# A graph network on one core: dense stretches between the edge passes by halves of the nodes, and four partial sums instead of eight

### What does this kernel compute?

```
h = relu(layernorm(x)); x = x + segment_sum(h[src] * edge_weight, dst)
h = relu(layernorm(x))
gate = silu(edge_attr @ W1.T + b1) @ W2.T + b2
gate = gate + sum(emb[type[src]] * (emb[type[dst]] @ adaptW.T))
msg = gate * h[dst] * (cw(edge_weight) * mult[dst])
agg = segment_sum(msg, src) / clip(segment_sum(mult[dst], src), 1e-8)
x = x + layernorm(h + agg) * gamma + beta
h = relu(layernorm(x))
a = exp(e - segment_max(e, dst)[dst]) / its segment_sum over dst
x = x + elu(segment_sum(h[src] * a, dst))
h = relu(layernorm(x))
y1 = segment_sum(h[src] * edge_weight, dst); y2 = segment_sum(y1[src] * edge_weight, dst)
out = x + (h + y1 + y2) / 3
```

### What does the change do?

- The second pass uses four partial sums instead of eight. The first pass has four, not eight, to clear.
- After the first pass: the steps run by halves of 49 blocks; ScalarE squares the centred values and makes the bf16 copies; ReLU, the factor 1/std and the node's multiplier are one operation, and the plain ReLU of `h` moves to the next stretch.
- After the second pass: four sums are loaded in two halves each, all but the last of eight without a wait; VectorE adds, scales and adds to `h` by halves; ScalarE squares.
- After the third pass: the ELU is formed in fused operations by halves, and ScalarE squares.
- After the fourth pass: its sums were gathered in a dense layout of 48 columns, and the last table is sent straight from them in one transfer; the averaging moves ahead of the clearing of the sums in the last pass.
- The output is formed and stored in two halves.

The helpers `layernorm_relu`, `split`, `std`, `chain` and `table_out` stay as they were. Declarations of semaphores are left out of the diff.

```diff
 C0 = C + GE
 CS = C + 1
 CT = C + 2
-K = 8
+K = 4
 TRASH = NPAD
 NR = NPAD + P
 CLEARS = 24
...
         wmax = sb("wmax", [P, 1])
         warm = sb("warm", [C, 1])
         far = sb("far", [P, NBW])
+        rstd = sb("rstd", [P, NB])
         dots = sb("dots", [P, G, GE])
         adaptg = sb("adaptg", [P, G])
         pen = scratch[:, 0:GW]
...
             else:
                 link(nv.tensor_tensor(dst, dst, bc(r), ALU.mult))
                 link(nv.tensor_tensor(dst, dst, mul.unsqueeze(1).to_broadcast([P, NB, C]), ALU.mult))
+        halves = [slice(0, NB // 2), slice(NB // 2, NB)]
+        def spread(a, b):
+            return a[:, b].unsqueeze(2).to_broadcast([P, NB // 2, C])
+        def centre(link, nv, s_centred, src, dst):
+            s = stat[:, 0, :]
+            for b in halves:
+                link(nv.tensor_reduce(out=s[:, b], in_=src[:, b, :], axis=X_AXIS, op=ALU.add))
+                link(nv.tensor_scalar(s[:, b], s[:, b], 1.0 / C, None, ALU.mult))
+                nv.tensor_tensor(dst[:, b, :], src[:, b, :], spread(s, b), ALU.subtract).then_inc(s_centred, 1)
+        def variance(link, nv, s_squared, s_var, turn, squares):
+            v = stat[:, 1, :]
+            for r, b in enumerate(halves):
+                nv.wait_ge(s_squared, 2 * turn + r + 1)
+                link(nv.tensor_reduce(out=v[:, b], in_=squares[:, b, :], axis=X_AXIS, op=ALU.add))
+            nv.tensor_scalar(v, v, 1.0 / C, LN_EPS, ALU.mult, ALU.add).then_inc(s_var, 1)
+        def square(act, s_centred, s_squared, turn, dst, squares):
+            for r, b in enumerate(halves):
+                act.wait_ge(s_centred, 2 * turn + r + 1)
+                nc.scalar.activation(squares[:, b, :], dst[:, b, :], ACT.Square).then_inc(s_squared, 1)
         def split(link, to, x, left):
...
                                              start=False, stop=True).then_inc(s_closed, 1)
-        def light_pass(order, name, src_table, cols, weights):
+        def light_pass(order, name, src_table, cols, weights, total, before=None):
...
                 @block.vector
                 def _(dve):
+                    if before is not None:
+                        before(dve)
                     nv.memset(acc_flat, 0.0).then_inc(s_clear, 1)
                     nv.memset(psum_acc[:, :, 0:CS], 0.0).then_inc(s_clear, 1)
                     dve.wait_ge(s_clear, 2)
...
                     def keep(win, s_made):
                         k = dve.snap(before_dve, min_val=0, max_val=NB)
-                        block_acc = acc[:, ds(k, 1), 0:cols].rearrange("p b c -> p (b c)")
+                        block_acc = total[:, ds(k, 1), 0:cols].rearrange("p b c -> p (b c)")
                         dve.wait_ge(s_kept, win)
                         dve.wait_ge(s_picked, win + 1)
                         nv.tensor_tensor(block_acc, block_acc,
...
         first_pass("l0", table0, C, w)
+        hm = scratch[:, 0:NB * C].rearrange("p (b c) -> p b c", c=C)
+        left1 = acc[:, 0:NB, 0:C]
         with nc.Block() as block:
             @block.vector
             def _(dve):
                 link = chain(dve, "s_epi0_chain")
+                for b in halves:
+                    link(nv.tensor_tensor(nodes[:, b, :], nodes[:, b, :], acc[:, b, 0:C], ALU.add))
+                centre(link, nv, s_centred1, nodes[:, :, :], h[:, :, :])
+                variance(link, nv, s_squared1, s_var1, 0, hm)
+                link(nv.memset(table[:, NB:NBW, :, :], 0.0))
                 link(nv.tensor_tensor(adapt[:, G:], adapt[:, G:], cw[:, :], ALU.mult))
-                link(nv.memset(table[:, NB:NBW, :, :], 0.0))
-                link(nv.tensor_tensor(nodes[:, :, :], nodes[:, :, :], acc[:, 0:NB, 0:C], ALU.add))
-                layernorm_relu(link, nv, s_var1, s_std1, 0, nodes[:, :, :], h[:, :, :])
-                hm = scratch[:, 0:NB * C].rearrange("p (b c) -> p b c", c=C)
-                link(nv.tensor_tensor(hm, h[:, :, :], multc[:, :].unsqueeze(2).to_broadcast([P, NB, C]), ALU.mult))
-                left = acc[:, 0:NB, 0:C]
-                split(link, table[:, 0:NB, :, 0:C], hm, left)
-                split(link, table[:, 0:NB, :, C:C + 1], multc[:, :].unsqueeze(2), left[:, :, 0:1])
-                split(link, table[:, 0:NB, :, C + 1:CT], segmax[:, 0:NB].unsqueeze(2), left[:, :, 0:1])
+                dve.wait_ge(s_std1, 1)
+                link(nv.reciprocal(rstd[:, :], stat[:, 3, :]))
+                link(nv.tensor_tensor(stat[:, 2, :], rstd[:, :], multc[:, :], ALU.mult))
+                for b in halves:
+                    nv.scalar_tensor_tensor(out=hm[:, b, :], in0=h[:, b, :], scalar=0.0, in1=spread(stat[:, 2, :], b),
+                                            op0=ALU.max, op1=ALU.mult).then_inc(s_hm, 1)
+                for r, b in enumerate(halves):
+                    dve.wait_ge(s_high, r + 1)
+                    nv.tensor_tensor(left1[:, b, :], hm[:, b, :], table[:, b, 0, 0:C], ALU.subtract).then_inc(s_left, 1)
+                small = stat[:, 0, :].unsqueeze(2)
+                split(link, table[:, 0:NB, :, C:C + 1], multc[:, :].unsqueeze(2), small)
+                split(link, table[:, 0:NB, :, C + 1:CT], segmax[:, 0:NB].unsqueeze(2), small)
+                for r, b in enumerate(halves):
+                    dve.wait_ge(s_middle, r + 1)
+                    link(nv.tensor_tensor(table[:, b, 2, 0:C], left1[:, b, :], table[:, b, 1, 0:C], ALU.subtract))
             @block.scalar
             def _(act):
+                square(act, s_centred1, s_squared1, 0, h[:, :, :], hm)
                 std(act, s_var1, s_std1, 0)
+                for r, b in enumerate(halves):
+                    act.wait_ge(s_hm, r + 1)
+                    nc.scalar.copy(table[:, b, 0, 0:C], hm[:, b, :]).then_inc(s_high, 1)
+                for r, b in enumerate(halves):
+                    act.wait_ge(s_left, r + 1)
+                    nc.scalar.copy(table[:, b, 1, 0:C], left1[:, b, :]).then_inc(s_middle, 1)
...
                     pool.wait_ge(s_scat[c], 16 * T // K)
         n49 = NB * CS
-        copies = [tbl_flat[:, 0:n49], scratch[:, 0:n49]]
+        half49 = n49 // 2
         flat_acc = acc_flat[:, 0:n49]
+        def copy_room(c, r):
+            if c == 3:
+                return tbl_flat[:, n49:n49 + half49] if r == 0 else tbl_flat[:, 0:half49]
+            return (acc_flat, tbl_flat, scratch)[c][:, r * half49:(r + 1) * half49]
         t2 = tbl_flat[:, 0:n49].rearrange("p (b c) -> p b c", c=CS)
+        sq2 = scratch[:, 0:NB * C].rearrange("p (b c) -> p b c", c=C)
+        agg = acc[:, 0:NB, 0:C]
         with nc.Block() as block:
             @block.sync
             def _(sp):
-                sp.dma_start(flat_acc, sums[0][0:NPAD, :].rearrange("(p b) c -> p (b c)", p=P)).then_inc(s_sum[2], 16)
-                for c in range(1, K):
-                    if c >= 3:
-                        sp.wait_ge(s_used, c - 2)
-                    sp.dma_start(copies[c % 2], sums[c][0:NPAD, :].rearrange("(p b) c -> p (b c)", p=P)).then_inc(s_sum[c % 2], 16)
+                for r in range(2):
+                    for c in range(K):
+                        if c == 3 and r == 1:
+                            sp.wait_ge(s_used, 1)
+                        sp.dma_start(copy_room(c, r), sums[c][0:NPAD, :].rearrange("(p b) c -> p (b c)", p=P)[:, r * half49:(r + 1) * half49]).then_inc(s_sum[r][c], 16)
                 table_out(sp, s_t2, s_t2out, table2, tbl_flat[:, 0:n49])
             @block.vector
             def _(dve):
                 link = chain(dve, "s_epi1_chain")
+                for b in halves:
+                    link(nv.scalar_tensor_tensor(out=h[:, b, :], in0=h[:, b, :], scalar=0.0, in1=spread(rstd, b), op0=ALU.max, op1=ALU.mult))
                 link(nv.tensor_tensor(nodes[:, :, :], nodes[:, :, :], betab[:, :].unsqueeze(1).to_broadcast([P, NB, C]), ALU.add))
-                dve.wait_ge(s_sum[2], 16)
-                for c in range(1, K):
-                    dve.wait_ge(s_sum[c % 2], 16 * ((c + 1) // 2))
-                    nv.tensor_tensor(flat_acc, flat_acc, copies[c % 2], ALU.add).then_inc(s_used, 1)
-                    dve.wait_ge(s_used, c)
-                tot = stat[:, 0, :]
-                link(nv.tensor_scalar(tot, acc[:, 0:NB, C], 1e-8, None, ALU.max))
-                link(nv.reciprocal(stat[:, 1, :], tot))
-                link(nv.tensor_tensor(acc[:, 0:NB, 0:C], acc[:, 0:NB, 0:C], stat[:, 1, :].unsqueeze(2).to_broadcast([P, NB, C]), ALU.mult))
-                link(nv.tensor_tensor(h[:, :, :], h[:, :, :], acc[:, 0:NB, 0:C], ALU.add))
+                for r, b in enumerate(halves):
+                    part = flat_acc[:, r * half49:(r + 1) * half49]
+                    dve.wait_ge(s_sum[r][0], 16)
+                    for c in range(1, K):
+                        dve.wait_ge(s_sum[r][c], 16)
+                        nv.tensor_tensor(part, part, copy_room(c, r), ALU.add).then_inc(s_used, 1)
```

(123 more changed lines are left out.)

### Where does the old version spend its time?

How to read it: one execution, slowest core, us unless ns; L and a number is a source line. 1 busy time by engine, 2 the same in 40 slices (tenths; PEclk the granted TensorE clock), 3 DMA queues, 4 the chain that set the end, 5 groups by cost and what they waited for, 6 DMA issues and landing times. The chain is left out here.

```text
span 14611.4 us, 229268 instructions
## 1 busy us (share of the span) xinstructions
PE 6196.8 (42%) x41742; PEld 4830.5 (33%) x41743; DVE 4470.0 (31%) x18451; ACT 3889.5 (27%) x13481; POOL 9177.6 (63%) x8348
## 2 busy tenths in 40 slices
PE   4444444444555555542333333333333333333333
PEld 2222222223444444432333333233333333333333
DVE  5444444445444444443111111211111121111111
ACT  3444444442333333321111111111111111111111
POOL 5555555556888888874666666566666656666665
DMA  4333333334555555551111111111111111111111
GB/s 117 104 104 102 103 101 102 101 101 57 62 62 61 62 61 61 62 87 35 16 16 16 16 16 16 20 16 16 16 16 16 16 22 16 16 16 16 16 16 21
DMA packets 812412, 690.95 MB, mean 47 GB/s; under 512 B 418932, under 2 KB 671220, under 8 KB 810119
## 3 DMA queue, kind: packets, MB, share of 16 engines
q0 software_dynamic: 452736, 234.14, 14.8%
q1 hardware_dynamic: 357051, 450.30, 11.6%
q10 hardware_dynamic: 2588, 6.12, 0.1%
HBM read 572.77 MB, written 117.06 MB: 47 GB/s over the span
## 5 line engine op out<-in xcount | busy, mean ns | idle before, releaser
L708 POOL DMA_INDIRECT table<-table,idx x4992 | 4822.8, 966 | 3230.0 <-ACT idx L715 1704.7
L786 PE MATMUL psum_acc<-table 128*128 128x48 f32 (+1 forms) x12288 | 2951.1, 417 | 5142.0 <-DVE acc L748 2400.8
L786 PEld LDWEIGHTS psum_acc<-table 128*128 128x128 f32 x12288 | 2734.4, 328 | 5358.7 <-issue 5315.2
L1045 POOL DMA_INDIRECT sums<-rows,idx x1664 | 2621.0, 1575 | 592.8 <-issue 431.5
L476 POOL DMA_INDIRECT rows<-table,idx x1668 | 1673.1, 1003 | 1550.8 <-ACT idx L528 1015.9
L759 DVE TENSOR_TENSOR table<-iota,dstf 128x512 f32 x1536 | 1064.5, 693 | 3025.5 <-issue 2113.7
L715 ACT CAST idx<-srow 128x4 int32 (+1 forms) x1266 | 243.4, 193 | 6334.1 <-DVEq L767 4216.7
L748 DVE TENSOR_TENSOR acc<-acc,psum_acc x1539 | 312.3, 203 | 3467.4 <-remote 2411.0
L961 PE MATMUL psum_exp<-table,onet 128*128 x6144 | 431.4, 219 | 1368.9 <-DVE onet L880 1135.9
L676 PE MATMUL psum_acc<-parts,onehot 128*128 128x48 bf16 x6144 | 338.4, 215 | 1574.5 <-DVE onehot L619 1386.4
L728 ACT ACTIVATE table<-table,w 128x48 f32<-128x48 f32 x3328 | 840.9, 324 | 26.8 <-DMA table<-table,idx 16.8
(11 more groups left out here) (171 smaller groups left out, 7187.4 us busy)
## 6 DMA issues: line engine op xcount, KB each, us to landing
drow<-rows_dram SPq DMA_DIRECT2D x832, 128.0 KB
lrow<-in_logit_rows SPq DMA_DIRECT2D x416, 256.0 KB
table<-table,idx POOLq DMA_INDIRECT x4992
srcrow<-rows_dram SPq DMA_DIRECT2D x416, 128.0 KB
hid_dram<-hid SPq DMA_DIRECT2D x416, 96.0 KB
hid<-hid_dram SPq DMA_DIRECT2D x416, 96.0 KB
rows<-table,idx POOLq DMA_INDIRECT x1668
sums<-rows,idx POOLq DMA_INDIRECT x1664
```

Source lines behind the costliest of these rows:

```text
L708: pool.indirect_dma_start(out=ring[:, u, 0:cols], out_offset=None, in_=src_table, in_offset=bass.IndirectOffsetOnAxis(ap=idx[:, u:u + 1], ...
L786: last = nc.tensor.matmul(psum_acc[:, ds(win & 1, 1), 0:cols].rearrange("p r c -> p (r c)"), hot[:, j % 2, u, :], ring[:, j * G + u, 0:col ...
L1045: pool.indirect_dma_start(out=sums[c], out_offset=bass.IndirectOffsetOnAxis(ap=idx[:, slot:slot + 1], axis=0), in_=rows[:, slot, 0:CS], in ...
```

### How fast was the old version?

| what | value |
|---|---|
| median of three runs | 14637.14 us (14630.46 to 14647.33) |
| the profiled execution | 14613.11 us, span 14611.4 us |
| GpSimd busy | 9177.6 us (63%) |
| TensorE busy | 6196.8 us (42%) |
| VectorE busy | 4470.0 us (31%) |
| ScalarE busy | 3889.5 us (27%) |
| HBM read, written | 572.77 MB, 117.06 MB |

### What happened to the run time?

Run time went down by 0.51%.

The changed kernel takes 14560.56 us (median of 5 runs, 14554.23 to 14566.2) against 14635.55 us for the kernel before (5 runs, 14626.74 to 14647.33): 75.0 us less, ratio 0.9949 with a 95% interval of 0.9934 to 0.9963, which is 54 to 97 us. The forecast was 14563 us.

What follows compares the result with a forecast made beforehand. Five edge passes fill nearly all the time, GpSimd bounding the scatter pass; between passes VectorE works alone. Savings of 16, 34, 10, 8 and about 5 us sum to 73 us: 14563 us, range 14535 to 14670.

Steps and rivals of the forecast that it cites:

- After the first pass: Stretch after the first pass: squares, separate product, two casts and about 1 us around the root go, 16 us less.
- Before the third pass: Stretch before the third pass: scaled sum ends near 6574 instead of 6609, 34 us; two squares give another 10.
- the pace of the loads: Before the third pass: sum copies arrive 6.7 us each, four by about 6563; VectorE's six half additions end near 6568.
- The danger that didn't come: Scatter pass: landings over 7.5 us by 0.5 us per group of four cost 208 us, about 14770 us; slower 0.17.
- The term that failed: Stretch after the third pass: squares and one 2.6 us operation leave VectorE, 8 us less.
- The term that was too small: Last table and output by halves: about 5 us less, as the postponed averaging, 10 us on VectorE, takes back part.

### Why was the prediction right, and where two terms were off?

**The main cause.** The change gains because whole passes of VectorE over the node tensors, and the waits for loads beside them, leave the stretches in which nothing else runs, while the scatter pass keeps its pace. The stretches and the end of the scatter pass became 75.8 us shorter in the traces, and the time fell by 75.0 us, with an interval of 54 to 97. Four partial sums instead of eight carry about 31 us of this: with that number alone changed the kernel took 14649.6 us against 14676.6, and the two parts that it touches shrank by 30.5 us. The squarings on ScalarE carry about 22 us: with them back on VectorE the three stretches grew by 22.5 us. The timed runs fix that size only roughly: they put the loss at 38 us, with 4 to 73 allowed. The remaining 23 us were mostly not taken apart by runs. The traces show them by place: 10.6 us at the last table and the output (3.3 of them by moving the averaging out of that stretch), some 9 us after the first pass (the joined product and the bf16 copies on ScalarE), and 4 us before the third pass, less 1 us after it.

**What was forecast stretch by stretch.** After the first pass 16 us were forecast (squares, the joined product, two casts, the wait for the root) and 15.3 came. Before the third pass 44 us were forecast, 34 for the loads and additions and 10 for two squarings, and 42.6 came. The reading of before that carried this was the pace of the loads, 6.7 us a sum: once only four sums are loaded, VectorE's own work sets the end. The six half additions ended 32.6 us after the first load, where 32 had been forecast, without a wait for a load between them. The last half of the scaled sum ended 38.6 us after that load against 72.4 before, 34 us less, as forecast. A cast of half the nodes takes ScalarE 2.15 us and a square 2.16, against 2.3 estimated, and VectorE's halves take 2.6, so both hide.

**The danger that didn't come.** A landing is the time from a scatter-add's start until its last bytes are added, so that the next one into the same sum may start. The forecast put it at 5.5 to 6 us, close under the 7.5 us that four chains allow, and gave a slower kernel a chance of 0.17. That is too long for the usual landing. With two chains, where each waits for the one two places back, the step grew from 1.88 to 2.28 us, so landing and going on take at most 4.56 us on average; the longest wait there puts one landing at about 6.1 us. The traces agree: where all sixteen updates of a scatter-add's semaphore are recorded (216 of 1664 after the change, 176 before), the last came 4.4 us after the start in the median, one in twenty took 5.8 us or more, and the longest 6.2 us after the change and 6.7 before. So 5.5 to 6 us is the slow end and not the rule, and even the slowest seen leave four chains about 1 us. With four sums and nothing else changed the pass took 3126.5 us, 3125.5 before.

The estimate's mistake was to take the 7.7 us between the last scatter-add and the next load as landing and a short change of block. The last landing was waited out 3.3 us after its start. Then a DRAIN of GpSimd's sequencer at the end of the pass took 3.93 us. With four sums that DRAIN takes 1.08 us in all five traces, with eight 3.93 in both, with two 4.47; the whole is 4.6 to 4.8, 7.7 and 7.5, and 8.2 us. It gave 3 us that the forecast didn't have. Why the DRAIN's length changes with the number of sums is not shown.

**The term that failed: after the third pass.** Forecast were 8 us, and 4.2 came. The step counted one 2.6 us operation as saved by fusing, and took it that the minimum by halves costs what the whole did. It doesn't: over 49 blocks it takes 2.60 us, over all 98 it had taken 2.61. Split at block 50, the two pieces took 1.41 and 1.36 us, and the stretch was another 2.4 us shorter. The trace of before showed it already, in a copy of 49 blocks that took 2.60 us. The trace's operands are 49 rows of 48 values on the strided side and one run of 2352 on the dense side. The Trainium skill, "VectorE: DVE Perf Modes", section "Mode 2×_2P — use both read ports for one tensor", has the fast mode of one-input operations depend on an outermost dimension that is even, or odd and equal on both sides. Counted as 49 against 2352, by that rule the trace agrees: 2.60 us for 49 blocks, 1.41 us for 50.

**The term that was too small: the last table and the output.** Forecast were 5 us. The fourth stretch lost 8.3 us and the output 2.3 us, 10.6 us together. The forecast took back part for the averaging, 10 us of VectorE's time that moved into the last pass. Its cost can't be seen: eight traces of that pass, with and without it, average 2619 us either way and differ by up to 20 us among themselves. The two misses, 4 us one way and 6 us the other, nearly cancel, which is luck; with the 3 us at the end of the scatter pass they make the difference between the 73 us forecast and the 75.8 us found.

**What stays open.** The profiled first pass was 28 us longer after the change than before, and 13 us longer in a second pair of profiles, both from one chip (3404.3 us with four sums, split at block 50, and 3391.5 with eight). Clearing less doesn't look like the cause. In the first pair GpSimd did 754 instructions before and 738 after between 160 and 1600 us, while both kernels were clearing, but 691 and 698 between 1660 and 3000 us, when only the one with eight sums still was. Two sums ended the pass at 3385.6 us. Other passes with the same work moved by as much (the third and fourth by +11.7 and -25.3 us), so this can be scatter between executions; a small cost of the sums' other placement in HBM is neither shown nor excluded. For the same reason part of the closeness of 75.0 us timed and 75.8 us in the stretches is luck.

### What carries over to other kernels?

Where stages are separated by a meeting of all engines, the stretch between them is a single queue on one engine: count its operations and their rows, and each one moved to an idle engine comes back in full as long as its half is shorter there. Chains of dependent transfers need only as many members as the slowest landing over issue time. A trial with too few of them measures the landing; the time from the last transfer of a pass to the next stretch doesn't, until the sequencer's waits and its DRAIN in it are told apart. When a tensor is cut in halves, look whether the pieces keep the rate of the whole before counting on it.

### What did the runs show of the hardware?

- A one-input float32 operation of VectorE from a strided tensor into a dense one ran at 0.55 ns an element over 98 blocks (2.61 us for 4704) and at 1.1 ns over 49 (2.60 us for 2352). With 50 and 48 blocks it was back at 0.59 ns (1.41 us for 2400 and 1.36 us for 2304). Two-input operations kept their 1.1 ns in every split.
- GpSimd's indirect gathers, which read their indices in SBUF and take 0.94 us alone, took 4.91 and 4.78 us beside VectorE operations of 5.06 us with two inputs, and 0.94 us beside a clearing of 4.14 us. With the two operations moved ahead of the pass, the first gathers took 0.94 us. The Trainium skill, "SBUF — State Buffer", section "Who interferes with whom", says that a VectorE instruction with two inputs in SBUF contends with a GpSimd instruction that reads SBUF, and that one with at most one input outside the fast modes doesn't; the trace agrees with both.
- A scatter-add of 128 rows into HBM was waited out 3.1 to 3.3 us after its start at the quiet end of the pass. With two chains inside the pass, landing and going on took at most 4.56 us on average, and single landings up to about 6.1 us.
- The time from the last scatter-add to the next stretch's load was 4.6 to 4.8 us with four sums, 7.5 and 7.7 us with eight and 8.2 us with two. The difference lies in GpSimd's DRAIN at the end of the pass: 1.08 us in five traces with four sums, 3.93 us in two with eight, 4.47 us in the one with two. No run explains its length.
